# An embedding and interaction network: dense features and later weights loaded behind the first blocks' slots, one look-up batch fewer in tile 0, and the last block's halves one after the other

## The chip, the cores and the metric

The kernel runs on one core of one Trainium2 chip. The metric is device time in microseconds (us) of one execution. TensorE, VectorE (DVE), ScalarE (ACT), GpSimd (POOL) and SyncE (SP) each run their own list of instructions in order and wait for one another by semaphores. DMAs are issued here by SP, ScalarE and GpSimd.

## What is computed

For each of 2048 samples, 39 ids pick one row of 16 numbers from each of 39 tables (1000 to 125000 rows). A compressed interaction network of two layers follows, and then a small dense network:

```python
e = jnp.stack([tbl_0[ids[:, 0]], ...], axis=1)          # 2048 x 39 x 16
for W in (W0, W1):                                       # both give 128 maps
    z = jnp.einsum('bmd,bnd->bdmn', X0, Xi)              # X0 = e, Xi = e, then the layer before
    Xi = jnp.einsum('bdp,po->bod', z.reshape(...), W)
z = sum over d of both layers' maps                      # 2048 x 256
h = relu(concat([z, dense_ctx]) @ W_top1 + b_top1)       # 272 -> 512
h = relu(h @ W_top2 + b_top2)                            # 512 -> 256
y = h @ W_top3
```

## The kernel before

The batch is cut into 16 tiles of 128 samples, a tile into two blocks, a block into two halves (chunks) of 32 samples, each 512 columns of (sample, dimension). So there are 32 blocks and 64 chunks.

**Embeddings.** 21 of the 39 tables are small. A *look-up batch* finds 3 or 4 fields of a tile in them without a gather: ScalarE takes the distance of each id to a row number (`take_distance`, line 396, from ids that SP has broadcast to all partitions with `load_wide`, line 326), VectorE makes a mask of it (line 599), TensorE multiplies table by mask (line 710), and VectorE picks and sums (lines 612, 619). `TILE_BATCHES = [6, 2] + [2] * 14` says how many batches each tile has; tile 0 looks up all 21 fields so, the others 8. What is left is gathered by GpSimd with one indirect DMA per field (line 379), 18 for tile 0 and 31 for each other, in the order of the tiles and as far ahead as four buffers of `emb` allow.

**Rows and slots.** ScalarE repeats a tile's embeddings three times over the partitions of `rows` (`repeat_rows`, lines 407 and 413; it waits for the tile's gathers and look-ups), TensorE turns them (line 695), ScalarE copies them to `cols` (line 436). SP then copies rotated pieces of `cols` into three slots (`rotate`, line 307, ten DMAs) and `left_in` (line 315, six DMAs), once per block. ScalarE also writes `rows` to DRAM and reads them back turned (`write_rows`, `read_rows`, lines 419 and 427), from which `fill_diagonal` makes `diag` (line 458).

**A block** has 12 steps, six pairs of slots for each of two halves. VectorE multiplies a pair (line 582, four buffers), TensorE sums it with the first layer's weights into `cin1_ps[half]` (`cin1`, line 725); the leftover pairs come as one product for both halves (lines 590, 736). Before, the halves alternate: step s is pair s // 2 of half s % 2. After the block ScalarE copies both halves to `x1_sb` (`store_x1`, line 443). In the next block TensorE sums *moments* of each half with `diag` (`sum_moments`, line 749, at steps 4 and 9) and ScalarE stores them (`store_moments`, line 449), which must be done before the next sum. The second layer (`cin2`, line 762) runs three fields at a time between the steps of the following tile. After the last block nothing is left to stand between: the two last sums, the dense products (line 858), 39 fields of the second layer, and the dense network of the last 256 samples.

**The dense features** are loaded with the top weights' last rows into a corner of `moments`, and split into three bfloat16 parts: ScalarE rounds (lines 502, 504), VectorE subtracts (line 635), in five pieces per round, at steps counted over the blocks (`DENSE_ROUND_AT`, `DENSE_REST_AT`).

**The order** of every engine is written out by hand: each has a loop over blocks and steps, and the tables of step numbers at the top of the file say what stands at which step. SP's list starts with ids, wide ids, tables and pair weights, then has the second layer's weights (`w1`), the dense features and the later layers' weights, and then the blocks.

## Time and profile before

| | |
|---|---|
| time, median of 3 runs | 808.88 us (807.21 to 810.32) |
| profiled execution | 806.71 us, its span 804.9 us |
| TensorE | 748.4 us busy, 93% of the span |
| VectorE, ScalarE, GpSimd | 364.3, 300.3 and 499.9 us busy |
| mean granted clock of TensorE | 0.985 of full speed |
| gathers | 483, line 379, from 3.9 us to 650.5 us |

Line numbers (L725) are those of the kernel before. Names are the program's, with buffer numbers left out: `w_sb` stands for `w0_sb` and `w1_sb`, `cin_ps` for both `cin1_ps`, `x_sb` for `x1_sb`. A time such as 34.71 is counted from the start of the span. What a row gives as the reason of idle time is what ended it.

### The profile page before, as it was taken

To read this page: it belongs to the slowest core of one execution; us is meant where nothing else is said; L and a number is where in the kernel's file an instruction comes from. 1 tells how busy PE (TensorE), PEld (TensorE's weight loads), DVE (VectorE), ACT (ScalarE), POOL (GpSimd) and SP (SyncE) were. 2 spreads that over 40 slices of the span, in tenths; PEclk is the share of its full clock that TensorE was granted. 3 is DMA by queue.
4 is the path that set the end of the run, shared out by engine and by line. 5 is a ranking of instruction groups with operands and counts; after the bars stand their busy time and mean duration, and the time that the engine had idled before them with its cause. 6 is when DMAs were issued, how large, how long until landed. Compare 5 with 4: busy or idle time off the path is not lost.

```text
span 804.9 us, 18492 instructions
## 1 busy us (share of the span) xinstructions
PE 748.4 (93%) x7738; PEld 708.4 (88%) x7738; DVE 364.3 (45%) x546; ACT 300.3 (37%) x444; POOL 499.9 (62%) x487
## 2 busy tenths in 40 slices
PE   3546999999999999999999999999999999999988
PEld 2546999999999999999999999999999999999977
DVE  4525564545444454445445454445445444534310
ACT  1323463432426252342525243252615334152221
POOL 6777777777777777777777777777777720000000
PEclk9978999999999999999999999999999999999999
DMA  8795767475663746475573737566483745436000
GB/s 203 285 145 132 127 159 130 135 128 147 91 171 42 188 80 141 119 112 161 61 190 50 160 98 128 148 78 177 47 192 78 126 132 108 130 48 170 20 2 0
DMA packets 114344, 97.39 MB, mean 121 GB/s; under 512 B 81191, under 2 KB 89439, under 8 KB 114006
## 3 DMA queue, kind: packets, MB, share of 16 engines
q1 hardware_dynamic: 32758, 82.01, 36.1%
q10 hardware_dynamic: 66048, 10.23, 12.5%
q0 software_dynamic: 15456, 3.99, 6.6%
q8 instruction: 61, 1.00, 0.5%
q14 instruction: 21, 0.17, 0.1%
HBM read 26.03 MB, written 5.12 MB: 39 GB/s over the span
## 4 chain that ended last, share of the span: by engine, by line
PE 79%; ACT 9%; DMA 4%; SPq 3%; issue 2%; ACTq 1%; DVE 1%; DVEq 0%
PE cin_ps L725 37%; PE cin_bank L762 14%; PE mom_ps L749 8%; ACT rows L413 6%; PE cin_ps L736 4%; PE turn_bank L778 3%; PE turn_bank L787 3%; PE turn_bank L710 3%; PE turn_bank L695 3%; DMA slots<-in_looked_ids 2%; SPq L307 2%; DMA slots<-cols 1%; ACT cols L436 1%; ACT distance L396 1%; PE turn_bank L794 1%
## 5 line engine op out<-in xcount | busy, mean ns | idle before, releaser
L379 POOL DMA_INDIRECT emb<-in_tbl,ids_sb x483 | 499.7, 1035 | 150.4 <-issue 146.9
L725 PE MATMUL cin_ps<-w_sb,pairs 128*128 128x128 f32 x3072 | 396.8, 278 | 15.8 <-DVE pairs L582 15.8
L725 PEld LDWEIGHTS cin_ps<-w_sb,pairs 128*128 128x128 f32 x3072 | 369.6, 194 | 25.3 <-issue 12.0
L582 DVE TENSOR_TENSOR pairs<-cols,slots 128x512 f32<-128x512 f32 x192 | 131.9, 691 | 228.4 <-PE cin_ps L725 169.4
L582 DVE TENSOR_TENSOR pairs<-slots 128x512 f32<-128x512 f32 x192 | 131.2, 690 | 145.1 <-PE cin_ps L725 144.2
L449 ACT COPY moments<-mom_ps 128x1280 f32<-128x1280 f32 x64 | 78.5, 1226 | 260.0 <-PE mom_ps L749 252.7
L762 PE MATMUL cin_bank<-moments,w_sb 128*128 128x128 f32 x1248 | 175.3, 278 | 0.0
L762 PEld LDWEIGHTS cin_bank<-moments,w_sb 128*128 128x128 f32 x1248 | 155.9, 193 | 3.1
L749 PE MATMUL mom_ps<-diag,x_sb 32*128 32x80 f32 x2048 | 72.5, 278 | 1.5 <-ACT moments L449 1.5
L749 PEld LDWEIGHTS mom_ps<-diag,x_sb 32*128 32x128 f32 x2048 | 62.9, 186 | 9.2 <-issue 1.6
L443 ACT COPY x_sb<-cin_ps 128x512 f32<-128x512 f32 x64 | 37.6, 587 | 80.9 <-PE cin_ps L725 80.9
L413 ACT COPY rows<-emb 128x468 f32<-128x468 f32 x64 | 60.7, 1002 | 0.0
L695 PE MATMUL turn_bank<-ident_sb,rows 128*128 128x128 f32 x240 | 37.5, 279 | 12.7 <-ACT cols L436 12.4
L710 PE MATMUL turn_bank<-looked_sb,high_hot 125*128 125x128 f32 x240 | 33.7, 286 | 11.8 <-DMA looked_sb<-in_looked_tables 11.1
L436 ACT COPY cols<-turn_bank 128x512 f32<-128x512 f32 x60 | 35.2, 586 | 21.6 <-PE turn_bank L695 11.8
L695 PEld LDWEIGHTS turn_bank<-ident_sb,rows 128*128 128x128 f32 x240 | 27.8, 143 | 15.8 <-ACT cols L436 15.3
L710 PEld LDWEIGHTS turn_bank<-looked_sb,high_hot 125*128 125x128 f32 x240 | 30.8, 201 | 12.1 <-DMA looked_sb<-in_looked_tables 11.1
L736 PE MATMUL cin_ps<-w_sb,left 56*128 56x128 f32 x512 | 38.1, 289 | 0.0
L619 DVE TENSOR_REDUCE emb<-chosen 128x64 f32<-128x512 f32 (+1 forms) x36 | 36.8, 1023 | 1.2
L736 PEld LDWEIGHTS cin_ps<-w_sb,left 56*128 56x128 f32 x512 | 31.9, 191 | 2.7 <-issue 0.2
L476 ACT ACTIVATE hid_sb<-turn_bank,bias_sb 128x256 f32<-128x256 f32 x29 | 12.2, 471 | 46.8 <-PE turn_bank L779 44.5
L778 PE MATMUL turn_bank<-res_sb,top1a_sb 128*128 128x256 f32 x112 | 28.1, 380 | 0.0
(76 smaller groups left out, 297.7 us busy)
## 6 DMA issues: line engine op xcount, KB each, us to landing
slots<-cols SPq DMA_DIRECT2D x224, 156.0 KB
slots<-cols SPq DMA_DIRECT2D x64, 200.0 KB
wide_ids<-in_looked_ids SPq DMA_DIRECT2D x32, 256.0 KB
emb<-in_tbl,ids_sb POOLq DMA_INDIRECT x483
left_in<-cols SPq DMA_DIRECT2D x64, 112.0 KB
turned_rows<-rows ACTq DMA_DIRECT2D x16, 312.0 KB
x0t<-turned_rows ACTq DMA_DIRECT2D x16, 312.0 KB
left_in<-cols SPq DMA_DIRECT2D x64, 78.0 KB
```

The lines of the kernel that those rows point to most:

```text
L379: pool.indirect_dma_start(out=emb[:, s % 2, t, f * DIM:(f + 1) * DIM], out_offset=None, in_=tables[f], in_offset=bass.IndirectOffsetOnAxis ...
L413: nc.scalar.copy(rows[:, dims, :ROWS].rearrange("p d (a m) -> p d a m", a=PARTS), by_dim[:, dims].unsqueeze(2).to_broadcast([P, TURN, PART ...
L436: nc.scalar.copy(dst, turned_ps.rearrange("p d b -> p b d")).then_inc(cols_done, 1)
L449: nc.scalar.copy(dst.rearrange("p m (j h b) -> p m j h b", j=SUBS, h=STRIPS), mom_ps[:, :, :SUBS * MOM].rearrange("p h (j b m) -> p m j h ...
L582: nc.vector.tensor_tensor(pairs[:, n % PAIR_BUFS, :], slot[x], slot[y], ALU.mult).then_inc(pairs_done, 1)
L695: last = nc.tensor.transpose(turned_ps[:, i, :], rows[:, quarter * TURN + i, :], ident_sb[:, :])
L710: last = mm(look_to[:, f * size:(f + 1) * size], high_hot[:HIGH, f * TILE:(f + 1) * TILE], table[:, at:at + size], start=True, stop=True)
L725: last = mm(cin1_ps[half][:, j * OUT:(j + 1) * OUT], pairs[:, n % PAIR_BUFS, j * P:(j + 1) * P], w0_sb[:, group, :], start=(group == 0 and ...
L736: last = mm(cin1_ps[half][:, j * OUT:(j + 1) * OUT], left[at, j * P:(j + 1) * P], w0_sb[at, GROUPS, :], start=False, stop=False, skip_grou ...
L749: last = mm(mom_ps[:, h, j * MOM:(j + 1) * MOM], x1_sb[strip, chunk % HALVES, j * OUT:(j + 1) * OUT], diag[strip, chunk % TILE_CHUNKS * SU ...
L762: last = mm(cin2_ps, w1_sb[:, m, :], moments[:, tile % 2, m, :], start=(m == 0), stop=(m == FIELDS - 1))
L778: mm(top_ps[:, j, :], top1a_sb[:, i, o:o + P], res_sb[:, i, :], start=(i == 0), stop=False)
```

## The change

- `TILE_BATCHES` starts with 5: tile 0 looks up 18 fields and gathers 21. `load_wide`, `take_distance`, mask, products and `choose` of the sixth batch fall away. `bank_free` loses entries that were not used.
- SP loads the dense features and their mask after the copies of block 0 (`load_dense`), and `w1`, the top weights and biases after those of block 1 (`load_layers`). The first round of the dense features moves from step 4 to step 8 of block 0, the first subtraction and the second round follow.
- The last block takes all six pairs of half 0 and then those of half 1. Its moments of the block before stand at steps 2 and 5, `fill_diagonal` at step 0, the leftover product at step 4 and its sums at step 6, the copy of half 0 after step 8 (ScalarE), and the sum of its moments (chunk 62) at step 9. Only chunk 63 is left behind the block.

```diff
--- before.py
+++ after.py
@@ -84,17 +84,19 @@
 LOW, LOW_1250 = 8, 10
 TENTH, TENTH_SHIFT = 6554, 16
 LOOK_BATCHES = ((0, 4, LOW), (4, 4, LOW), (8, 4, LOW), (12, 3, LOW_1250), (15, 3, LOW_1250), (18, 3, LOW_1250))
-TILE_BATCHES = [6, 2] + [2] * (TILES - 2)
+TILE_BATCHES = [5, 2] + [2] * (TILES - 2)
 LOOKED_FIELDS = [sum(count for _, count, _ in LOOK_BATCHES[:n]) for n in TILE_BATCHES]
 GATHERED = [(FIELDS - n) * 16 for n in LOOKED_FIELDS]
 DENSE_PIECES = 5
-DENSE_ROUND_AT = (4, STEPS + 6, 2 * STEPS + 5)
-DENSE_REST_AT = (STEPS + 1, 2 * STEPS + 3)
+DENSE_ROUND_AT = (8, STEPS + 7, 2 * STEPS + 5)
+DENSE_REST_AT = (STEPS + 5, 2 * STEPS + 3)
 
 DISTANCE_AT, HOT_AT, LOOK_AT, CHOOSE_AT = (2, 8), (7, 12), (7, 17), (11, 21)
 MOMENTS_AT = (4, 9)
 LEFT_AT = 9
 LEFT_PRODUCT_AT = 8
+LAST_MOMENTS_AT = (2, 5)
+LAST_PRODUCT_AT, LAST_HALF_AT = 4, 9
 MASKS_AT = 3
 ROWS_AT = (0, 0, 1, 2)
 TURNS_AT = 2
@@ -104,6 +106,25 @@
 CIN2_AT = 11
 CIN2_STEP = 3
 RESULT_AT = 0
+
+
+def order_of(block):
+
+
+    if block < BLOCKS - 1:
+        return [(step // HALVES, step % HALVES) for step in range(STEPS)]
+    return [(group, half) for half in range(HALVES) for group in range(GROUPS)]
+
+
+def moments_at(block):
+
+
+    return LAST_MOMENTS_AT if block == BLOCKS - 1 else MOMENTS_AT
+
+
+def left_at(block):
+
+    return GROUPS if block == BLOCKS - 1 else LEFT_AT
 
 
 def batches_before(tile):
@@ -223,7 +244,7 @@
         mom_banks = [mom_ps[:, h, :] for h in range(STRIPS)]
         first_look_ps = [turn_bank[:, :], cin1_ps[0][:, :], cin1_ps[1][:, :], cin2_bank[:, :], *mom_banks[2:]]
         second_look_ps = [turn_bank[:, :], cin2_bank[:, :], *mom_banks[2:], turn_bank[:, :]]
-        bank_free = (1, 4, 5, 6, 7)
+        bank_free = (1, 4)
         first_turn_ps = [bank.rearrange("p (d b) -> p d b", b=TILE) for bank in (cin1_ps[0][:, :], cin1_ps[1][:, :], *mom_banks[:2])]
         MOM = STRIP_SAMPLES * MOMENTS
         top_halves = [top_ps[:, j, :] for j in range(2)]
@@ -343,12 +364,17 @@
             sp.dma_start(pair_raw[:, :, :, :], pair_w).then_inc(pair_loaded, 16)
             for i in range(TILE_BATCHES[1]):
                 load_wide(1, i)
-            sp.dma_start(w1_sb[:, :, :], w1).then_inc(w1_loaded, 16)
-            sp.dma_start(dense_mask_sb[:, :, :], dense_mask).then_inc(dense_loaded, 16)
-            sp.dma_start(dense_raw, dense_w).then_inc(dense_loaded, 16)
-            for dst, src in ((top1a_sb, w_top1a), (top2_sb, w_top2), (top3_sb, w_top3),
-                             (bias1_sb, b_top1), (bias2_sb, b_top2)):
-                sp.dma_start(dst.ap(), src).then_inc(top_loaded, 16)
+            def load_dense():
+
+                sp.dma_start(dense_mask_sb[:, :, :], dense_mask).then_inc(dense_loaded, 16)
+                sp.dma_start(dense_raw, dense_w).then_inc(dense_loaded, 16)
+
+            def load_layers():
+
+                sp.dma_start(w1_sb[:, :, :], w1).then_inc(w1_loaded, 16)
+                for dst, src in ((top1a_sb, w_top1a), (top2_sb, w_top2), (top3_sb, w_top3),
+                                 (bias1_sb, b_top1), (bias2_sb, b_top2)):
+                    sp.dma_start(dst.ap(), src).then_inc(top_loaded, 16)
 
             def store_y(s):
 
@@ -363,6 +389,10 @@
                     for i in range(2):
                         load_wide(tile_of(block) + 2, i)
                 rotate(block)
+                if block == 0:
+                    load_dense()
+                if block == 1:
+                    load_layers()
             store_y(N_SUPER - 2)
             store_y(N_SUPER - 1)
             sp.wait_ge(y_stored, 16 * N_SUPER)
@@ -437,7 +467,8 @@
 
             def store_x1(block, half):
                 chunk = HALVES * block + half
-                act.wait_ge(pairs_used, STEPS * block + STEPS - HALVES + half + 1)
+                act.wait_ge(pairs_used, STEPS * block + order_of(block).index((GROUPS - 1, half)) + 1)
+                act.wait_ge(left_used, block + 1)
 
                 at_least(act, mom_sum, STRIPS * (chunk - 1))
                 nc.scalar.copy(x1_sb[:, half, :], cin1_ps[half][:, :]).then_inc(x1_done, 1)
@@ -519,11 +550,11 @@
                             store_cols(following, step - TURNS_AT, turn_ps)
                         if step == READ_AT:
                             read_rows(following)
-                    if odd and step == MASKS_AT:
+                    if odd and step == (0 if block == BLOCKS - 1 else MASKS_AT):
                         for i in range(STRIP_SAMPLES):
                             fill_diagonal(tile, i)
-                    if step in MOMENTS_AT and block:
-                        store_moments(HALVES * (block - 1) + MOMENTS_AT.index(step))
+                    if step in moments_at(block) and block:
+                        store_moments(HALVES * (block - 1) + moments_at(block).index(step))
                     if block == 0 and step == FIRST_WRITE_AT:
                         write_rows(0)
                     if block == 0 and step == FIRST_READ_AT:
@@ -537,7 +568,11 @@
                     if top_step(block, step):
                         s, which = top_step(block, step)
                         TOP_STEPS[which](s)
-                for half in range(HALVES):
+                    if block == BLOCKS - 1 and step == LAST_HALF_AT - 1:
+                        store_x1(block, 0)
+                    if block == BLOCKS - 1 and step == LAST_HALF_AT:
+                        store_moments(CHUNKS - 2)
+                for half in range(1 if block == BLOCKS - 1 else 0, HALVES):
                     store_x1(block, half)
 
             act.wait_ge(look_loaded, 32)
@@ -552,11 +587,9 @@
             act.wait_ge(const_loaded, 32)
             for block in range(BLOCKS):
                 run_block(block)
-            for chunk in range(CHUNKS - HALVES, CHUNKS):
-                store_moments(chunk)
-                if chunk == CHUNKS - HALVES:
-                    store_sums(TILES - 2)
-                    store_cin2(TILES - 2)
+            store_sums(TILES - 2)
+            store_cin2(TILES - 2)
+            store_moments(CHUNKS - 1)
             store_sums(TILES - 1)
             store_cin2(TILES - 1)
             hidden1(N_SUPER - 1, 0, end_hidden1[:2])
@@ -568,7 +601,7 @@
         def _(dve):
             def multiply(block, step):
                 n, b = STEPS * block + step, block % 2
-                group, half = step // HALVES, step % HALVES
+                group, half = order_of(block)[step]
                 x, y = SLOT_PAIRS[group]
                 slot = [base_of(block, half)] + [slots[:, b, u, half * COLS:(half + 1) * COLS] for u in range(SLOTS - 1)]
                 if step == 0:
@@ -674,7 +707,7 @@
             for block in range(BLOCKS):
                 for step in range(STEPS):
                     multiply(block, step)
-                    if step == LEFT_PRODUCT_AT:
+                    if step == (LAST_PRODUCT_AT if block == BLOCKS - 1 else LEFT_PRODUCT_AT):
                         multiply_left(block)
                     if batch_at(block, step, 3):
                         choose(*batch_at(block, step, 3), turn_bank[:, :])
@@ -714,7 +747,7 @@
             def cin1(block, step):
 
                 n = STEPS * block + step
-                group, half = step // HALVES, step % HALVES
+                group, half = order_of(block)[step]
                 pe.wait_ge(pairs_done, n + 1)
                 if group == 0:
 
@@ -823,9 +856,11 @@
                     if following and 0 <= step - TURNS_AT < QUARTERS:
                         turn_next(following, step - TURNS_AT)
                     cin1(block, step)
-                    if step in MOMENTS_AT and block:
-                        sum_moments(HALVES * (block - 1) + MOMENTS_AT.index(step))
-                    if step == LEFT_AT:
+                    if step in moments_at(block) and block:
+                        sum_moments(HALVES * (block - 1) + moments_at(block).index(step))
+                    if block == BLOCKS - 1 and step == LAST_HALF_AT:
+                        sum_moments(CHUNKS - 2)
+                    if step == left_at(block):
                         cin1_left(block)
                     if batch_at(block, step, 2):
                         following_tile, i = batch_at(block, step, 2)
@@ -847,8 +882,7 @@
 
                             pe.wait_ge(chosen_done, batches_before(tile + 1) + 1)
                         TOP_STEPS[which](s)
-            for chunk in range(CHUNKS - HALVES, CHUNKS):
-                sum_moments(chunk)
+            sum_moments(CHUNKS - 1)
 
             end = N_SUPER - 1
 
```

The order of SP's queue from the head into block 0, before: `w1_sb`, the dense loads and the top weights, then the ten copies to `slots` and the first of `left_in`.

```order
L326 DMA wide_ids<-in_looked_ids 128x512 x2
L346 DMA w_sb<-in_w 128x4992
L347 DMA dense_mask_sb<-in_dense_mask 128x4
L348 DMA moments<-in_dense_w 128x2560
L351 DMA top1a_sb<-in_w_top1a 128x1024
L351 DMA top_sb<-in_w_top 128x1024
L351 DMA top_sb<-in_w_top 128x2
L351 DMA bias_sb<-in_b_top 128x4
L351 DMA bias_sb<-in_b_top 128x2
L307 DMA slots<-cols 39x1024 x2
L307 DMA slots<-cols 50x1024
```

Now, from the last copy of block 0 on:

```order
L336 DMA left_in<-cols 17x512
L369 DMA dense_mask_sb<-in_dense_mask 128x4
L370 DMA moments<-in_dense_w 128x2560
L347 DMA wide_ids<-in_looked_ids 128x512 x2
L328 DMA slots<-cols 39x1024 x2
...
L336 DMA left_in<-cols 17x512
L374 DMA w_sb<-in_w 128x4992
L377 DMA top1a_sb<-in_w_top1a 128x1024
L377 DMA top_sb<-in_w_top 128x1024
```

So the dense features now stand between the copies of block 0 and block 1, and the weights between those of block 1 and block 2.

On ScalarE, block 0 up to the first rows of tile 1, before and now (casts of `moments` are the first round of the dense features, `x0t<-turned_rows` is `read_rows`):

```order
L419 DMA turned_rows<-rows 2048x1x39
L502 CAST moments<-moments 128x512 x5
L427 DMA x0t<-turned_rows 128x16x39
L443 COPY x_sb<-cin_ps 128x512 x2
L407 COPY rows<-emb 128x16x11
```

```order
L449 DMA turned_rows<-rows 2048x1x39
L533 CAST moments<-moments 128x512 x2
L457 DMA x0t<-turned_rows 128x16x39
L533 CAST moments<-moments 128x512 x2
L474 COPY x_sb<-cin_ps 128x512 x2
L437 COPY rows<-emb 128x16x11
L443 COPY rows<-emb 128x4x117 x2
L533 CAST moments<-moments 128x512
```

The first casts now stand behind a later load and ahead of the read of the turned rows; the fifth stands among the rows of tile 1.

On TensorE, the last steps of block 31, before and now, with buffer numbers:

```order
L749 MATMUL mom_ps<-diag,x1_sb 128x80 x16
L736 MATMUL cin1_ps0<-w0_sb,left 128x128
...
L725 MATMUL cin1_ps0<-w0_sb,pairs 128x128 x4
L762 MATMUL cin2_bank<-moments,w1_sb 128x128 x3
L725 MATMUL cin1_ps1<-w0_sb,pairs 128x128 x4
L762 MATMUL cin2_bank<-moments,w1_sb 128x128 x3
L749 MATMUL mom_ps<-diag,x1_sb 128x80 x32
L858 MATMUL turn_bank<-dense_sb 128x256
```

```order
L758 MATMUL cin1_ps1<-w0_sb,pairs 128x128 x4
L782 MATMUL mom_ps<-diag,x1_sb 128x80 x16
L795 MATMUL cin2_bank<-moments,w1_sb 128x128 x3
L758 MATMUL cin1_ps1<-w0_sb,pairs 128x128 x4
L795 MATMUL cin2_bank<-moments,w1_sb 128x128 x3
L758 MATMUL cin1_ps1<-w0_sb,pairs 128x128 x4
L795 MATMUL cin2_bank<-moments,w1_sb 128x128 x3
L782 MATMUL mom_ps<-diag,x1_sb 128x80 x16
L892 MATMUL turn_bank<-dense_sb 128x256
```

One of the two sums of moments that stood together at the end (x32) now stands two steps earlier.

## Rows read from the trace of the kernel before

**Rows 1.** The page, part 1: span, and busy time of TensorE.

```profile
span 804.9 us, 18492 instructions
PE 748.4 (93%) x7738; PEld 708.4 (88%) x7738; DVE 364.3 (45%) x546; ACT 300.3 (37%) x444; POOL 499.9 (62%) x487
```

**Rows 2.** The chain of waits, 0 to 120 us: start us, us, what.

```profile
5.25 19.06 DMA slots<-in_looked_ids
...
33.66 0.97 DVE emb L619
```

**Rows 3.** Timeline of VectorE: start us, us, line, operation, tiles, count [idle before <-releaser].

```profile
31.04 0.96 DVE L619 TENSOR_REDUCE emb<-chosen 128x48 f32<-128x480 f32 x1
...
65.49 0.69 DVE L590 TENSOR_TENSOR left<-left_in 128x512 f32<-128x512 f32 x1 [3.53 <-DMA left_in<-cols]
...
97.77 1.29 DVE L582 TENSOR_TENSOR pairs<-cols,slots 128x512 f32<-128x512 f32 x2 [1.48 <-DMA slots<-cols]
```

**Rows 4.** Timeline of ScalarE: where the rows of tiles 0 to 4 start.

```profile
34.71 0.50 ACT L407 COPY rows<-emb 128x176 f32<-128x176 f32 x1 [3.45 <-DVE emb L619]
...
74.37 0.50 ACT L407 COPY rows<-emb 128x176 f32<-128x176 f32 x1
...
112.82 0.50 ACT L407 COPY rows<-emb 128x176 f32<-128x176 f32 x1
...
154.71 0.50 ACT L407 COPY rows<-emb 128x176 f32<-128x176 f32 x1
...
200.45 0.49 ACT L407 COPY rows<-emb 128x176 f32<-128x176 f32 x1
```

**Rows 5.** Windows, gathers alone (line 379): stretch, length, busy (count), clock, DMA share, GB/s.

```profile
0.00:26.35 26.35, 17.22 (x18) 1.00 0.85 236
26.35:65.95 39.60, 30.16 (x31) 0.87 0.83 196
65.95:106.22 40.27, 30.84 (x31) 0.87 0.61 122
106.22:148.40 42.18, 32.73 (x31) 1.00 0.70 153
```

**Rows 6.** Timeline of GpSimd: gathers 21, 52, 83 and 114 of the stream.

```profile
29.12 0.94 POOL L379 DMA_INDIRECT emb<-in_tbl,ids_sb  x1 [0.30 <-issue]
...
69.15 0.94 POOL L379 DMA_INDIRECT emb<-in_tbl,ids_sb  x1 [0.30 <-issue]
...
109.00 1.25 POOL L379 DMA_INDIRECT emb<-in_tbl,ids_sb  x1 [0.30 <-issue]
...
151.25 0.95 POOL L379 DMA_INDIRECT emb<-in_tbl,ids_sb  x1 [0.30 <-issue]
```

**Rows 7.** DMA issues, 0 to 30 us: tensors, queue, count, KB, median us to landing.

```profile
w_sb<-in_w SPq DMA_DIRECT2D x1, 2496.0 KB, 18.5
moments<-in_dense_w SPq DMA_DIRECT2D x1, 1280.0 KB, 19.1
...
high_sb<-in_high_const SPq DMA_DIRECT2D x1, 1.0 KB, 2.8
```

**Rows 8.** Timeline of SP's queue: last of block 1's copies, first of block 2's.

```profile
67.98 4.54 SPq L315 DMA_DIRECT2D left_in<-cols  x6
...
87.49 10.10 SPq L307 DMA_DIRECT2D slots<-cols  x10
```

**Rows 9.** Windows, all engines, while the weights were moving (last column GB/s).

```profile
25.00:30.00 5.00, 3.87 (x12) 3.13 (x12) 3.84 (x6) 1.23 (x2) 3.78 (x5) 1.00 1.02 400
```

**Rows 10.** Timelines of TensorE and ScalarE at the end of the last block.

```profile
778.27 1.13 PE L749 MATMUL mom_ps<-diag,x_sb 32*128 32x80 f32 x32
780.91 1.13 PE L749 MATMUL mom_ps<-diag,x_sb 32*128 32x80 f32 x32 [1.51 <-ACT moments L449]
783.53 0.37 PE L858 MATMUL turn_bank<-dense_sb 128*128 128x256 bf16 x1 [1.49 <-ACT moments L449]
...
777.70 0.59 ACT L443 COPY x_sb<-cin_ps 128x512 f32<-128x512 f32 x1 [0.98 <-PE cin_ps L725]
```

## Prediction, before the changed kernel was run

> **What bounds the kernel now.** I read the page first. TensorE is busy for 748.4 of 804.9 us [rows 1], so only its idle time can be won: some at the head, some at the very end. The chain of waits tells of the head. One load of wide indices, issued at 5.25, holds the look-ups until 24.3, and the reduction that fills the last looked-up field begins at 33.66 [rows 2]. ScalarE then starts to repeat the rows of tile 0 at 34.71 [rows 4]. From there the slots are copied, multiplied and summed block by block.
>
> The second view is GpSimd's. Its gathers form one stream without a pause: 18 of tile 0 by 26.35, then 31 for each tile, which take 39.6, 40.3 and 42.2 us [rows 5]. Nothing on the chain waits for them. The reader should set the landing of each tile's last gather beside the start of its rows on ScalarE: this is slack that the chain does not show. ScalarE starts the rows of tiles 1, 2 and 3 at 74.37, 112.82 and 154.71, those of tile 4 at 200.45 [rows 4], each right behind the copy of the block before. From here on TensorE's work is dense, so a delay of rows delays everything after, and later tiles give nothing back.
>
> The third view is the end. After the last pair products, two sums of moments stand one behind the other, and the second waits for ScalarE to empty the banks of the first [rows 10].
>
> The parts are summed against the profiled execution, 806.71 us with a span of 804.92, so 1.79 lie around it. That execution is 2.2 below the median of the three runs, 808.88; I take the difference found and apply it to the median.
>
> **Part 1, five look-up batches in tile 0 instead of six: 2.6 us at the head.** The fifth batch's reduction ends at 31.04 + 0.96 = 32.00 [rows 3]. The sixth is gone. So the rows of tile 0 could start at 32.1 rather than 34.71: 2.6 us. They need gather 21 now. That is issued at 29.12 [rows 6]. The trace shows no landing for a gather; a load of 1 KB from SP lands 2.8 us after its issue [rows 7], and I take that for a gather as well. Bounds are 0.94 us, the issue itself [rows 6], and 4 us: this allows half as much again for sharing the engines, a choice of mine. So gather 21 lands at 31.9, about when it is wanted; the bounds cost nothing or 1 us of the 2.6.
>
> **Part 2, three more gathers: this takes the 2.6 back.** The stream is unbroken, so gather n stays where it was, and each tile's last is the third after the one that it had. Counting on from [rows 5], these are the gathers issued at 69.15, 109.00 and 151.25 [rows 6] for tiles 1, 2 and 3. With 2.8 us to land:
> tile 1: 72.0, rows wanted at 74.37: 2.4 us of room;
> tile 2: 111.8 against 112.82: 1.0 us;
> tile 3: 154.05 against 154.71: 0.7 us.
> After tile 3 the room grows, since tile 4's rows come 45.7 us later [rows 4] and 31 gathers take 42. So whatever the head wins, from tile 3 on the kernel can be at most **0.7 us** earlier. With 0.9 us for the landing the room is 2.6 us, with 4 us it is negative, minus 0.5. I take 0.7, from the nearest row.
>
> The gathers' own pace could shift with what VectorE does beside them. One is 0.94 us busy with 0.30 between, but one takes 1.25 [rows 6] and the average of a tile is up to 42.2/31 = 1.36 from start to start [rows 5]. The Trainium skill, *SBUF — State Buffer*, "Who interferes with whom", says that a VectorE instruction with two SBUF inputs holds up a GpSimd instruction that reads SBUF; the products here are such ones, and the stretched gather agrees. As the same products run in every tile, I leave the pace; one or two stretched gathers more or fewer move the cap by 0.3 to 0.6 us.
>
> **Part 3, the loads moved.** *Out of the head.* The late wide-index load was issued at 5.25 [rows 2] and the weights behind it in SP's order. They can only have slowed it by sharing the engines: I take nothing; the bound is the 2.8 us of the 1 KB load on one side and the 19.06 of the row on the other, and all of it falls under the cap of part 2.
> *Dense features behind the first block's slots.* SP issues them at about 57.6 - 2.6 = 55. 1280 KB is 1.31 MB: at the 196 GB/s that moved from 26 to 66 us [rows 5] it is 6.7 us, at the 400 GB/s of the weights [rows 9] 3.3. They stand behind the left-over rows, which VectorE waits for until 65.49 in the run before [rows 3], and ahead of block 1's slots. ScalarE waits for them at step 8 of block 0, ahead of its read of the transposed rows and of the copies of block 0's sums. They land at 62.9 + 3.3 to 6.7 = 66 to 70, and then come four casts, each about as long as a copy of that size, 0.59 [rows 10]: done by 69 to 72. Two such copies stand ahead of tile 1's rows, so they begin at about 72.9 and are wanted at 70.3. So this is hidden or costs up to 2 us, within the 2.4 us that tile 1 would otherwise wait for gathers less what it has won; I take 0, since the cap of 0.7 bites later. The fifth cast now stands among the rows of tile 1, 0.6 us, and is covered in the same way.
> *First-layer and top weights behind block 1's slots.* SP issues the last of block 1's by 67.98 + 4.54 = 72.5 and the first of block 2's at 87.49 [rows 8]: 15 us of nothing, in which 6 issues fit (ten take 10.1). Their data are 2496 KB [rows 7] and twice 512 KB, 3.6 MB: 9 us at 400 GB/s and 18 at 196. From 71 that ends at 80 to 89, and block 2's slots are issued at about 85.5. I take the early half, since these are long rows, as in the stretch that moved 400 GB/s: cost 0.
> The Trainium skill, *DMA: Bandwidth & Descriptors*, "Queues, rings and completion order", speaks against this edit: on a DMA engine the descriptors of one issuing queue are taken in ring order. By that rule whatever of the weights is left at 85.5 is paid by block 2's slots in full.
>
> **Part 4, the last block.** The half-0 products now come first, so moments of chunk 62 are summed inside the block. TensorE does the same work, and the pause between the last two sums goes: in the run before it starts the first of them at 778.27, the second at 780.91 and the dense products at 783.53 [rows 10], 2.6 us for each, of which 1.13 are its own work. After the change one sum stands among the products, so all that follows comes 1.1 us later than 778.27: the second sum starts at 779.4, and 2.6 us behind it, at 782.0, the dense products: **1.5 us** sooner. The sum also needs ScalarE's copy of the last products; before it ran from 777.70 for 0.59 [rows 10] and so ended just as TensorE came to the sum, beside three fields of the second layer, and so it will again. Bounds: 1.2 if the copy is not quite hidden, 1.5 at best; zero if a wait arises earlier in the block, where VectorE needs the third slot two steps sooner. I see no such wait, since no later work stands in SP's queue and that block's slots are issued while block 30 runs.
>
> **Sum.** 0.7 + 1.5 = 2.2 us: 806.7 - 2.2 = 804.5 for the profiled execution, and 808.88 - 2.2 = **806.7 us** for the median. 0.5% of the time is 4.0 us, about what a measurement of this kernel can tell from no change; I forecast no change.
>
> **Rivals.**
> *A, the head's win gets through.* Gathers land sooner than I think, or their pace rises when weights do not share the DMA engines. For it: no wait for a gather is seen anywhere. Against it: gather 114 cannot land before its issue ends at 152.2, so at most 2.5 us pass. 2.5 + 1.5 = 4.0: 804.9 us.
> *B, the weights stand in block 2's way* (slower). TensorE already ran dry there: VectorE waits for a slot until 97.77 [rows 3]. If the weights land as late as they did in the head, 18.5 us after issue [rows 7], that is 90 for the first layer and about 95 with the rest behind it. Block 2's slots are issued from 85 on and would move from about 87. Every us after 87 is then added; 8 late, less the 2.6 that the head won, is 5.4 later at block 2, and less 1.5 at the end 3.9: 812.8 us. Half of that, 1.9, is 810.8. It decides from the point where the weights end after 87. For it: the copies of slots need the whole queue. Against it: almost nothing else moves between 72.5 and 87.5.
> *C, ScalarE is held by the dense features.* If they land 19 us after issue, as in the head [rows 7], that is 74 to 75, the sums of block 0 are copied by 78 and tile 1's rows start 3 to 4 us late: 3.0 - 1.5 = 1.5 slower, 810.4.
> *D, the last block gains nothing*, because of a new wait in its first half: 808.2.
>
> **Chances.** Forecast 0.60, A 0.15, B 0.10, C 0.08, D 0.07. The range takes the forecast with its bounds (cap minus 0.5 to 2.6, end 1.2 to 1.5: 804.8 to 808.2), A, and the light half of B and C; with a median of three that itself scatters by 1.5 us: 803.6 to 810.2. Faster by over 0.5%: most of A with favourable scatter and some of the forecast, 0.14. Slower by over 0.5%: the heavy half of B, 0.04. Within: 0.82.
>
> **What would show it.** Right: the rows of tile 0 start near 32.1; those of tile 3 near 154, with ScalarE now idle ahead of them for the first time in tiles 1 to 3, and then the same spacing to the end; the dense products of the end within 1.5 us of 781.3, and no pause between two sums of moments. Wrong: tile 3's rows at 152.5 or sooner (A), TensorE idle for over 2 us at the start of block 2 with slots landing after 99 (B), or ScalarE idle ahead of a cast in block 0 until 73 or later (C).

## The result, and the profile after

The changed kernel takes 816.5 us (median of 4 executions, 813.17 to 817.67), the kernel before 808.05 beside it (805.6 to 810.32): ratio **1.0094**, interval 1.0064 to 1.0125. It is slower by 0.9%, where 806.7 us and no change were forecast.

The profiled execution took 813.17 us with a span of 811.4, 6.5 more than before. The medians are 8.4 apart: the profiled execution is the shortest of the four, and the rest is not in the trace. The first view is the page, parts 1 and 4:

```profile
span 811.4 us, 18476 instructions
...
PE 749.2 (92%) x7732; PEld 709.9 (87%) x7732; DVE 363.0 (45%) x543; ACT 299.4 (37%) x443; POOL 502.2 (62%) x490
...
PE 76%; ACT 9%; POOL 6%; issue 4%; DMA 2%; ACTq 1%; SPq 1%; DVE 0%
```

TensorE is 0.8 us busier than before [rows 1], so over the whole span most of the 6.5 us is idle time. GpSimd is on the chain of waits with 6%. The chain shows where it leaves again:

```profile
53.25 0.94 POOL emb L409
54.50 1.20 POOL emb L409
56.00 0.94 POOL emb L409
57.25 1.28 POOL emb L409
58.84 1.41 POOL emb L409
60.56 1.43 POOL emb L409
...
71.27 6.58 DMA emb<-in_tbl,ids_sb
```

This is the stream of gathers and then the landing of gather 52, the last of tile 1. It is issued at 71.27, not 69.15 [rows 6]. Of these 2.1 us, 1.35 stood already at gather 21, which is issued at 30.47 instead of 29.12 (gather 2 took 1.85 us instead of 0.95); the rest came up later, the gathers above that took up to 1.43 us among it. Gather 52 then needs 6.58 us to land. ScalarE's timeline shows what hangs on it (line numbers here are 21 to 34 higher than before):

```profile
32.94 0.48 ACT L437 COPY rows<-emb 128x176 f32<-128x176 f32 x1 [6.65 <-DMA emb<-in_tbl,ids_sb]
...
63.03 0.62 ACT L533 CAST moments<-moments 128x512 bf16<-128x512 f32 x1 [22.42 <-DMA moments<-in_dense_w]
63.04 0.40 ACTq L457 DMA_DIRECT2D x0t<-turned_rows  x1
63.55 1.65 ACT L533 CAST moments<-moments 128x512 bf16<-128x512 f32 x3
65.39 0.58 ACT L474 COPY x_sb<-cin_ps 128x512 f32<-128x512 f32 x1 [0.19 <-PE cin_ps L758]
...
77.87 0.48 ACT L437 COPY rows<-emb 128x176 f32<-128x176 f32 x1 [11.00 <-DMA emb<-in_tbl,ids_sb]
...
83.07 0.53 ACTq L449 DMA_DIRECT2D turned_rows<-rows  x1
...
95.48 0.37 ACTq L457 DMA_DIRECT2D x0t<-turned_rows  x1
95.95 0.62 ACT L533 CAST moments<-moments 128x512 bf16<-128x512 f32 x1 [3.29 <-DMA turned_rows<-rows]
```

The head went well: rows of tile 0 start 1.8 us sooner than in [rows 4]. ScalarE then stands 22.42 us at the first cast of the dense features, with the read of tile 0's turned rows (x0t) behind it. Block 0 is finished soon all the same (its sums are copied at 65.39), but this is worth nothing here: rows of tile 1 start at 77.87, 3.5 us later than before, after 11.00 us of idle ScalarE. VectorE, SP's queue and the second layer's weights (`w1`, which the prediction calls the first-layer weights) in the same stretch:

```profile
103.45 1.29 DVE L615 TENSOR_TENSOR pairs<-cols,slots 128x512 f32<-128x512 f32 x2 [3.85 <-DMA slots<-cols]
```

```profile
73.44 0.42 SPq L374 DMA_DIRECT2D w_sb<-in_w  x1
...
91.54 8.47 SPq L328 DMA_DIRECT2D slots<-cols  x8
```

```profile
w_sb<-in_w SPq DMA_DIRECT2D x1, 2496.0 KB, 16.8
```

These weights landed 16.8 us after 73.44, at 90.3, just before block 2's first slots are issued at 91.54. Set beside [rows 3, 4, 8], the loss up to tile 2 adds up: 3.5 at rows of tile 1; from there to block 2's first slots 13.67 against 13.12, so 0.6; from the slots to the products that need the third slot 11.91 against 10.28, so 1.6; from these to rows of tile 2, at 120.05, 16.60 against 15.05, so 1.5. Together 7.2 us. Rows of tiles 3 and 4 keep it (161.9, 207.6). The end gives 0.7 back.

The last 1.5 us are the clock. Windows of all engines (stretch, length, then TensorE, its weight loads, VectorE, ScalarE, GpSimd, clock, DMA share, GB/s) for this last stretch, after and then before:

```profile
103.45:120.05 16.60, 15.85 (x175) 15.33 (x176) 14.12 (x22) 6.11 (x10) 12.86 (x13) 0.90 0.67 178
```

```profile
97.77:112.82 15.05, 14.30 (x175) 13.77 (x176) 12.93 (x20) 6.12 (x10) 11.70 (x12) 1.00 0.59 164
```

The same 175 products of TensorE took 15.85 us instead of 14.30, and its idle time was 0.75 us in both. What came before it, after and then before:

```profile
70.00:80.00 10.00, 4.30 (x19) 4.14 (x20) 3.94 (x7) 2.13 (x3) 7.87 (x8) 0.68 1.01 254
80.00:90.00 10.00, 7.89 (x71) 7.40 (x70) 4.26 (x8) 6.42 (x11) 7.56 (x9) 0.63 1.08 260
```

```profile
70.00:80.00 10.00, 7.27 (x54) 6.70 (x50) 7.70 (x12) 6.10 (x9) 7.56 (x9) 0.84 0.23 60
80.00:90.00 10.00, 9.64 (x96) 9.44 (x97) 4.65 (x8) 6.78 (x11) 7.75 (x8) 0.84 0.74 63
```

Read the last three columns: where the DMA engines had rested (share 0.23) they are full now. TensorE worked 4.30 of 10 us from 70 to 80 and was then granted 0.63 from 80 to 90, where it had 0.84. Its two levels are 1.2 and 2.4 GHz, 0.5 and 1.00 in these columns, so such a mean is a mixture of the two.

### The profile page after: what moved, and what is told of

Same layout as the page of the kernel before. It is cut to its first block, busy times and chain, and to the rows that moved or that the text cites. A ratio compares the mean times of both kernels' runs of the same rounds, so it can differ in the third digit from the quotient of the medians.

```text
span 811.4 us, 18476 instructions
## 1 busy us (share of the span) xinstructions
PE 749.2 (92%) x7732; PEld 709.9 (87%) x7732; DVE 363.0 (45%) x543; ACT 299.4 (37%) x443; POOL 502.2 (62%) x490
## 4 chain that ended last, share of the span: by engine, by line
PE 76%; ACT 9%; POOL 6%; issue 4%; DMA 2%; ACTq 1%; SPq 1%; DVE 0%
PE cin_ps L758 36%; PE cin_bank L795 14%; PE mom_ps L782 8%; ACT rows L443 7%; POOL emb L409 6%; PE cin_ps L769 4%; PE turn_bank L811 3%; PE turn_bank L820 3%; PE turn_bank L743 3%; PE turn_bank L728 3%; ACT cols L466 1%; ACT distance L426 1%; ACTq L449 1%; PE turn_bank L827 1%; DMA slots<-cols 1%
```

## The experiments

Three ideas compete. *Gathers*: three more gathers make rows of tile 1 late. *Slots*: rival B of the prediction, the weights take the time of the DMA engines from block 2's slots. *Starving*: while the weights move, transfers of short packets (gathers, tile 0's turned rows being read, tile 1's being written) come late, and ScalarE, which waits in order, passes this on.

Each ratio is to the kernel before, measured beside the run, with its 95% interval. The kernel before had a median of 808.49 us beside e1 to e4, 806.57 beside e5 to e8 and 807.12 beside e9 to e12, so ratios are to be compared and not medians. The last two columns are from one profiled execution, in us from the start of the span; it was the shortest of its run in the change, e2, e3, e6 and e11, and the longest in e12 (810.42). "Moved" is what stands behind the first blocks' slots, the other loads stand in the head; every kernel but before has the new last block.

| run | batches | moved | median us | ratio | rows of tile 1 | rows of tile 2 |
|---|---|---|---|---|---|---|
| before | 6 | none | 808.05 | | 74.4 | 112.8 |
| the change | 5 | all | 816.5 | 1.0094 (1.0064 to 1.0125) | 77.9 | 120.0 |
| e1 | 6 | none | 806.42 | 0.9972 (0.9957 to 0.9987) | 75.3 | 113.2 |
| e2 | 5 | none | 807.81 | 0.9993 (0.998 to 1.0006) | 75.6 | 113.9 |
| e3 | 6 | all | 818.17 | 1.0119 (1.0098 to 1.0141) | 73.7 | 124.1 |
| e4 | 5 | dense | 809.13 | 1.0008 (0.9994 to 1.0023) | 77.5 | 116.8 |
| e5 | 5 | second layer, top | 808.72 | 1.0023 (1.001 to 1.0036) | 76.8 | 115.7 |
| e6 | 6 | all; read early | 820.46 | 1.0187 (1.0163 to 1.0211) | 73.1 | 123.9 |
| e7 | 6 | as e6, top behind block 3 | 809.25 | 1.0044 (1.0021 to 1.0068) | 73.3 | 114.8 |
| e8 | 5 | all; second layer in five loads | 812.29 | 1.006 (1.0036 to 1.0085) | 76.8 | 119.7 |
| e9 | 6 | second layer | 807.45 | 1.0004 (0.999 to 1.0018) | 74.0 | 114.3 |
| e10 | 6 | top | 805.26 | 0.9984 (0.9969 to 1.0) | 73.8 | 112.1 |
| e11 | 6 | second layer, paced | 807.83 | 1.0019 (1.0004 to 1.0035) | 73.3 | 114.6 |
| e12 | 6 | top, behind block 3 | 805.38 | 0.998 (0.9967 to 0.9993) | 75.6 | 115.2 |

### One part at a time (e1 to e5)

**e1, the last block alone**, with all loads in the head and six batches.

```diff
-TILE_BATCHES = [5, 2] + [2] * (TILES - 2)
-DENSE_ROUND_AT = (8, STEPS + 7, 2 * STEPS + 5)
-DENSE_REST_AT = (STEPS + 5, 2 * STEPS + 3)
+TILE_BATCHES = [6, 2] + [2] * (TILES - 2)
+DENSE_ROUND_AT = (4, STEPS + 6, 2 * STEPS + 5)
+DENSE_REST_AT = (STEPS + 1, 2 * STEPS + 3)
...
+            load_layers()
+            load_dense()
+            load_top()
```

> The changed kernel with six look-up batches in tile 0 and all loads in the head, as before: only the last block's order is left of the change. Every theory says the same here: in the changed kernel the stretch from block 31's first products to the dense products was 1.1 us shorter and what follows 0.35 us longer, so 0.7 to 0.8 us under the kernel before, with tile 3's rows still at about 154.7. If it is 1.5 us or more faster, the end was masked by something else in the changed kernel.

0.9972: the last block gives 2.3 us in the median (the interval goes from 1.1 to 3.5), more than the 0.7 to 0.8 that were expected. e1 is faster than both kernels. In its profile the dense products start 74.6 us behind the rows of tile 15, against 75.6 before: 1.0 us won. Behind them the same 78 products took another time, at another clock. TensorE, e1, then the change:

```profile
782.91 0.27 PE L895 MATMUL turn_bank<-dense_sb 128*128 128x256 bf16 x1 [1.51 <-ACT moments L483]
...
783.35 8.87 PE L798 MATMUL cin_bank<-moments,w_sb 128*128 128x128 f32 x78
```

```profile
789.66 0.27 PE L892 MATMUL turn_bank<-dense_sb 128*128 128x256 bf16 x1 [1.51 <-ACT moments L480]
...
790.09 10.50 PE L795 MATMUL cin_bank<-moments,w_sb 128*128 128x128 f32 x78
```

**e2, e1 with five batches** (`TILE_BATCHES` as in the change).

> The last block's order and five look-up batches in tile 0, all loads in the head. Theory W (the weights loaded behind block 1's slots did the harm): gather 52 lands by 73, tile 1's rows start by 74, tile 3's at 154.0 to 154.7, and the kernel is 0.8 to 1.5 us under the one before. Rival G (three more gathers ahead of each tile are what costs, whatever the loads): tile 1's rows start at 77 or later and the kernel is 4 to 6 us slower than before.

Neither theory's mark was met: rows of tile 1 start at 75.6, and the kernel is as fast as the one before. The saving of 2.6 us does not show: 0.21% more than e1. With the loads in the head, rows of tile 0 start at 35.6 and wait for gather 21, which landed 6.14 us after its issue at 29.44.

**e3, all loads moved, six batches** (only `TILE_BATCHES` differs from the change).

> The last block's order and all loads moved, but six look-up batches in tile 0, so three gathers fewer. Theory W: gather 49 lands by about 70, ahead of the weights, so tile 1's rows start at 70 to 71; but block 2's slots still meet the weights, and tile 2's rows start at 110 to 114: between 4 us faster and 1 slower than before. Rival G: the gathers were all of the harm, tile 2's rows at 108.5 and the kernel 4 to 5 us faster. If tile 1's rows still start at 77 the dense features or the weights hold ScalarE in another way.

It is slower than either theory allowed: 1.5% more than e1, and no faster than with five batches (the intervals overlap). Rows of tile 1 start *earlier* than before, at 73.7. So *gathers* holds for tile 1: with all loads moved, the three gathers are 4.2 us there (77.9 against 73.7). And a second, larger loss lies behind tile 1. ScalarE and TensorE, e3:

```profile
63.48 0.41 ACTq L457 DMA_DIRECT2D x0t<-turned_rows  x1
...
92.11 1.52 ACT L489 ACTIVATE diag<-x0t,mask_sb 128x624 f32<-128x624 f32 x2 [10.28 <-DMA x0t<-turned_rows]
```

```profile
93.77 1.58 PE L782 MATMUL mom_ps<-diag,x_sb 32*128 32x80 f32 x24 [8.30 <-ACT diag L489]
```

312 KB of turned rows, asked for at 63.48, were not there before 92.11. By 73, about when the weights were sent (71.85), 1489 of their 2048 packets had gone through; the last ones came late. DMA by queue, e3, 76 to 81 us (packets, MB, share; q10 is ScalarE's, q1 SP's, q0 GpSimd's), then 84 to 87:

```profile
q1 hardware_dynamic: 110, 1.67, 91.6%
q0 software_dynamic: 75, 0.02, 2.0%
...
q10 hardware_dynamic: 51, 0.01, 1.1%
```

```profile
q10 hardware_dynamic: 1469, 0.23, 62.6%
q1 hardware_dynamic: 490, 0.40, 41.2%
```

From 78.89 on the write of tile 1's turned rows stands in the same queue. In 79 to 82, e3, and then in the same time of the kernel before, where that write was issued at 79.15 and no weights moved:

```profile
q1 hardware_dynamic: 83, 0.99, 84.7%
...
q10 hardware_dynamic: 12, 0.00, 0.4%
```

```profile
q10 hardware_dynamic: 1638, 0.26, 74.3%
```

While the weights moved, ScalarE's queue got 51 packets through in 5 us; when most of them had gone, 1469 in 3 us. This is what starving looks like. The Trainium skill, *DMA: Bandwidth & Descriptors*, "Queues, rings and completion order", says that each DMA engine takes turns between queues, one packet at a time: by that a queue of short packets gets few bytes beside long ones, which agrees in direction. It is not the whole, as turns of one for one would give both queues as many packets, and here 12 of q10 stand beside 83 of q1.

**e4, only the dense features moved**, and **e5, only the layers' weights moved**, both with five batches.

```diff
 e4
+            load_layers()
+            load_top()
...
-                if block == 1:
-                    load_layers()
```

```diff
 e5
-DENSE_ROUND_AT = (8, STEPS + 7, 2 * STEPS + 5)
-DENSE_REST_AT = (STEPS + 5, 2 * STEPS + 3)
+DENSE_ROUND_AT = (4, STEPS + 6, 2 * STEPS + 5)
+DENSE_REST_AT = (STEPS + 1, 2 * STEPS + 3)
...
+            load_dense()
...
-                if block == 0:
-                    load_dense()
```

> The changed kernel, but the second layer's weights and the top weights are loaded in the head as before; only the dense features stand behind block 0's slots. Theory W: gather 52 lands within 3 us of its issue, tile 1's rows start at 72 to 74, tile 3's at 154 to 155, and the kernel is 0.5 to 1.5 us faster than before. Rival D (the dense features, which hold ScalarE's casts and stand ahead of block 1's slots): tile 1's rows start at 77 or later and it stays 4 to 7 us slower.

> The changed kernel, but the dense features are loaded in the head with their old steps; only the second layer's and the top weights stand behind block 1's slots. Theory S (while the weights' rows of 19968 bytes are served, small packets of other queues hardly get a turn): gather 52, issued at 70 to 71, lands 5 us or more later, tile 1's rows start at 76 to 78, tile 2's at 117 to 120, and the kernel is 0.4 to 0.9% slower than before. Rival D (the dense features in their new place make half of the harm): within 0.2% of before.

e4 missed both of its marks. Its weights are loaded in the head, and still rows of tile 1 start at 77.5, since gather 52, issued at 70.17, takes even longer to land than in the change. The chain of waits and the windows, e4:

```profile
70.17 7.35 DMA emb<-in_tbl,ids_sb
```

```profile
70.00:78.00 8.00, 3.32 (x15) 3.32 (x16) 3.19 (x5) 1.56 (x5) 6.00 (x7) 0.70 0.99 185
```

So the weights are not what makes the landing long: 7.35 us here against 6.58 in the change. The engines are full in this stretch without them, at a share of 0.99. In e7 and e11 below, the last gather of tile 1 is issued at 66.14 and 66.40 and takes 7.2 and 6.85 us, where the weights are sent from 73.24 and 71.38 on. In e5 gather 52 took 7.86 us, as *starving* forecast, but rows of tile 2 (115.7) and the ratio came out better than *starving* had them.

Alone the moves cost little against e2: dense 0.15% (the intervals overlap), layers 0.30%. With the last block (-0.28%) and the batch (+0.21%) the parts sum to 0.38%. The change has 0.94%: **0.56%, or 4.5 us, appear only when both are moved.** The intervals of the four ratios behind this figure together leave it uncertain by some 0.4%. The two moves are not independent in time either: in e5 SP sends the weights at 68.51 and they land at 84.8, in the change at 73.44 and 90.3. Whether this shift makes the joint part was not tested.

### What the joint part is (e6 to e8)

**e6, e3 with tile 0's turned rows read at step 7**, ahead of the casts. **e7, e6 with the top weights behind block 3.**

```diff
-FIRST_WRITE_AT, FIRST_READ_AT = 2, 10
+FIRST_WRITE_AT, FIRST_READ_AT = 2, 7
 e7 also
+                if block == 3:
+                    load_top()
```

> As the run with six batches and all loads moved (818 us), with one number changed: ScalarE's first read of the turned rows at step 7 of block 0, ahead of the wait for the dense features, not step 10 behind it. Theory S: that read is done before the weights start, the diagonal of tile 0 is filled at about 82 instead of 92, TensorE's wait of 8.3 us goes, tile 2's rows start at 113 to 117 instead of 124, and the kernel takes 807 to 812 us. If the read's place is not the cause, tile 2's rows stay at 122 or later.

> The same, and the top weights and biases (1 MB in rows of 4096 bytes) behind block 3's slots, the second layer's weights alone behind block 1's. Theory S and theory W: block 2's slots and the write of tile 1's rows find the engines free 2 to 3 us sooner, tile 2's rows start 0 to 3 us sooner than in the run beside it, and the kernel is 0 to 0.4% faster than that one. If tile 2's rows reach 109 to 110 the kernel beats the one before by 0.5%.

e6 does what was meant: the read is issued at 49.74 and the masks are made at 80.79, without a wait. Yet it is slower than e3 (1.0187 against 1.0119), where 807 to 812 us were expected. So the late read is not *the* cause. ScalarE and TensorE, e6:

```profile
78.42 0.52 ACTq L449 DMA_DIRECT2D turned_rows<-rows  x1
...
80.79 1.52 ACT L489 ACTIVATE diag<-x0t,mask_sb 128x624 f32<-128x624 f32 x2
...
102.09 0.37 ACTq L457 DMA_DIRECT2D x0t<-turned_rows  x1
102.55 0.62 ACT L533 CAST moments<-moments 128x512 bf16<-128x512 f32 x1 [15.99 <-DMA turned_rows<-rows]
```

```profile
106.48 1.84 PE L758 MATMUL cin_ps<-w_sb,pairs 128*128 128x128 f32 x7 [12.80 <-ACT x_sb L474]
```

Now the *write* of tile 1's turned rows is late: issued at 78.42, landed at 102.09, 23.7 us. ScalarE stands at the read behind it, and behind that stand the copies of block 1's sums, for which TensorE waits 12.80 us. ScalarE's queue, 78 to 91 us, e6:

```profile
q10 hardware_dynamic: 1932, 0.30, 20.8%
```

The weights, sent at 75.00, had landed at 89.5, and by 91 most of the write's 2048 packets were through; the last of them took until 102.09 beside block 2's slots. So the weights can account for the write's slow start, but not for all of its lateness. Without the top weights in that stretch, e7 has 13.3 us for the same write (78.59 to 91.87), 5.60 us of idle ScalarE instead of 15.99, and 1.0044. In the change it is 12.4 us, with 3.29 idle. In e1 the write is out of the way after 9.1 us at most. So one cover failing uncovers the next: a different transfer of short packets is late in e3 and in e6, and in both ScalarE's order makes a wait of TensorE of it.

**e8, the change with the second layer's weights in five loads**, rows of 4096 B instead of 19968.

```diff
-                sp.dma_start(w1_sb[:, :, :], w1).then_inc(w1_loaded, 16)
+                for m in range(0, FIELDS, 8):
+                    sp.dma_start(w1_sb[:, m:min(m + 8, FIELDS), :], w1[:, m:min(m + 8, FIELDS), :]).then_inc(w1_loaded, 16)
...
-                        pe.wait_ge(w1_loaded, 16)
+                        pe.wait_ge(w1_loaded, 5 * 16)
```

> The changed kernel, the second layer's weights loaded as five DMAs of 8 fields (rows of 4096 bytes, the last 3584) instead of one with rows of 19968, in the same place, same bytes. Theory S, packets take turns: gather 52 lands within 3 to 4 us instead of 6.6, tile 1's rows start at 75 or before instead of 77.9, the write of tile 1's rows lands by 90 instead of 95.5, and the kernel takes 809 to 813 instead of 816.5. Rival V (the volume on the engines does it, whatever the rows' length): tile 1's rows stay at 77 to 78 and the time at 815 to 818.

1.006 against 1.0094, with intervals that overlap: inconclusive. The time lies where *starving* had it (809 to 813), but the marks in the trace do not: gather 52 lands 6.74 us after its issue and rows of tile 1 start at 76.8, not by 75, and rows of tile 2 gain 0.3 us. If the row length does something, it is not most of it.

### Which load, and how it is sent (e9 to e12)

All with six batches and dense features in the head. e11 also has TensorE wait for five loads of `w1`, as e8 does.

```diff
 e9: load_dense() and load_top() in the head
 e10: load_layers() and load_dense() in the head
+                if block == 1:
+                    load_top()
 e11: e9 with
+                for m in range(0, FIELDS, 8):
+                    sp.wait_ge(pairs_done, STEPS + 1 + m // 4)
+                    sp.dma_start(w1_sb[:, m:min(m + 8, FIELDS), :], w1[:, m:min(m + 8, FIELDS), :]).then_inc(w1_loaded, 16)
 e12: e10 with
+                if block == 3:
+                    load_top()
```

> e1 (six batches, last block's order) with w1_sb alone, 2.5 MB in rows of 19968 B, behind block 1's slots; dense features and top weights in the head. Starving (the long rows keep the short packets of the fourteenth to last gathers of tile 1 and of tile 1's turned rows waiting): the harm of the run with both moved stays almost whole, rows of tile 2 at 115 to 118 us, ratio to before 0.999 to 1.004. Bytes alone (each moved megabyte costs the same): 2.5 of 3.5 MB, ratio about 1.000. Neither (the top weights do it): 0.997 like e1.

> e1 with the top layers' weights alone, 1 MB in rows of 4096 B, behind block 1's slots. Starving by long rows: little harm, rows of tile 1 at 75 to 76 us and of tile 2 at 113 to 114, ratio 0.997 to 0.999. If it is the place and not the row length: the last gather of tile 1 lands over 2 us late, ratio 1.000 to 1.002.

> e9 with w1_sb as five loads of 8 fields (512 KB each, rows of 4096 B), each sent only when VectorE has made two more products of block 1 (about 3.5 us apart). Starving by a burst: with the loads spread thin, the last gather of tile 1 lands within 3.5 us of its issue and its turned rows are stored within 9 us; rows of tile 2 at 113 to 114.5, ratio 0.997 to 0.999, clearly under e9. If the same bytes cost the same however they are sent: the ratio of e9 within 0.1%.

> e1 with the top layers' weights behind block 3's slots, w1_sb and dense features in the head. By my reading the loads in the head cost nothing there: ratio 0.997 like e1, within 0.1%. If the head's DMA share is what sets rows of tile 1, its 1 MB (2.6 us at 400 GB/s) less shows as up to 0.3% : 0.994. It is the version that could beat e1.

e9: the second layer's weights alone cost 0.32% against e1, with rows of tile 2 at 114.3, just ahead of what starving gave (115 to 118); its ratio fits both theories. e10: the top weights alone cost nothing that can be told (0.9984). e11 **missed**: paced, the weights should have cost clearly less than in e9. It gave 1.0019 against 1.0004, with intervals that overlap. Its write of turned rows took 10.7 us, that of e9 at most 9.9, so nothing was there to be relieved. No sign is left that a single moved load pays for coming as a burst. e12 gives 0.998: taking 1 MB out of the head wins nothing over e1, as I had read it.

## Why the prediction was wrong

**Part 1, right in size.** Rows of tile 0 were forecast for 32.1 and started at 32.94, waiting 6.65 us for gather 21, issued at 30.47 instead of 29.12 [rows 6]. It landed 2.5 us after its issue, near the 2.8 that were taken, with the engines' share at 0.10 from 28 to 34. The fields were ready even sooner than forecast. VectorE, the last reduction:

```profile
28.70 0.96 DVE L652 TENSOR_REDUCE emb<-chosen 128x48 f32<-128x480 f32 x1
```

So at 29.66, not at 32.00, as the late wide-index load landed 2.4 us sooner with the other loads gone. I had taken nothing for that. It is lost in the wait for the gather.

**Part 2, right in kind, wrong in place and size.** The gathers cap the head's win, but already at tile 1. Two terms failed. "Gather n stays where it was": gather 52 came 2.1 us later. "2.8 us to land", taken from a load of 1 KB on idle engines: it took 6.58, beyond my bound of 4. So 72.0 became 77.85, and room of 2.4 us became a loss of 3.5. The 2.8 is near the truth where the engines rest, and wrong where block 1's copies fill them: 7.35 us in e4, with no weights moving. So the long landing does not depend on the weights of part 3, and by any landing that was seen at this place (6.58 to 7.86 us) a gather issued at 69.15 is there at 75.7 or later, not by 74.37. The Trainium skill, *DMA: Bandwidth & Descriptors*, "Anatomy of one DMA — SWDGE (gpsimd) path", gives about 2 us and a small share for the bytes; the trace has 6.58 here with the engines' share at 1.01, and the measurement decides. Tiles 2 and 3, where I saw the cap, never waited for a gather.

**Part 3 is the step that failed most.** Both of its moves were put at 0. Against e2, which differs from the change only in where the loads and the dense casts stand, they cost 1.01%, or 8.2 us; against e1, with six batches, e3 lost 1.47%. "I take the early half ... cost 0": the weights landed at 90.3, 16.8 us after issue and not 9, though DMA moved 254 and 260 GB/s in all. The bandwidth of an empty stretch, 400 GB/s [rows 9], was taken for one in which gathers, turned rows and slots move too. I also asked only whether *slots* would come late (rival B), not what else lands between 70 and 95 and who waits in order behind it: the gathers of tile 1, the turned rows read and written, with ScalarE behind each. For the dense features I looked at the casts' own end. They were done by 65.2, sooner than my 69 to 72, so rival C fell (ScalarE idle to 63.0, not 74). What they moved was the read queued behind the cast, from about 50 to 63.04; the prediction names it and gives it no price. In the change nobody waits for it (the masks are made at 85.92 without a wait), in e3 ScalarE waits 10.28 us.

**Part 4, about right.** Forecast 1.5 us (1.2 to 1.5). Up to the dense products e1 shows 1.0, in the median 2.3. In the profiled executions another 0.9 us lies in the 78 products behind the pause, with the clock at its upper level in e1 and mixed before. One execution of each does not show whether the medians differ by it. No wait arose, so D fell.

**The rivals.** B had the sign, with 3.9 us in its heavy case, and its mark of slots awaited after 99 came true (103.45). Its mechanism did not: the weights had landed at 90.3, before block 2's slots were issued at 91.54. SP's queue moved 12 packets from 88 to 91.5. What now lay beside these slots was the read of tile 1's turned rows, issued at 95.48 instead of 87.78 behind its late write; that it delayed them is argued from the times, not tested. In the change block 2's slots explain 1.6 us of the loss, and tile 1's rows, which waited for the gather, 3.5. B was given 0.10; a chance for "two small delays in the same stretch, one behind the other" was missing altogether. The whole slow side had 0.18 with B and C, and 0.04 beyond 0.5%, too little, since the forecast rested on four covers of 1 to 3 us in one stretch.

**What is shown and what stays open.** Shown: the fifth batch wins nothing once three gathers replace it; the last gather of tile 1 takes about 7 us to land with or without the weights beside it; the layers' weights alone cost 0.3%, the dense features alone too little to tell; both moved cost some 0.6% more together with five batches, give or take 0.4%, and e3 stands 1.5% above e1 with six; in e3 and e6 a late short-packet transfer and ScalarE's order hold TensorE for 8.3 and 12.8 us. Open: how the joint part divides between the hold at the dense casts and the bytes themselves. Leaving the loads where the change puts them, with the first casts one block later, would tell it apart; this was not tried.

## What to carry to other kernels

A stretch in which the DMA engines rest is no free room: list every transfer that lands in it, the small ones too, and for each who waits and what is queued behind that waiting instruction. Price a landing by a row from a stretch that is as full as the new one, not from an empty one. When several covers of 1 to 3 us lie in one stretch, test them one by one and then together, as here the parts sum to 0.4% and the whole costs 0.9%.

## What the runs showed of the hardware that I had not expected

312 KB in 2048 short packets took from at most 8.6 us (before) to 23.7 us (e6) to be written, and up to 28.6 us to be read (e3); in e6 and e3 loads of 3.6 MB moved beside them for part of that time. A gather landed 2.5 us after its issue where the DMA engines' share was 0.10 (gather 21 of the change), 6.14 us after it with the loads in the head (e2), and 7.35 us after it at a share of 0.99 that block 1's copies and turned rows made, without any load of weights (e4).

Behind the same pause of 1.5 us near the end, 78 products took 8.87 (e1, e2, e3), 9.79 (before) or 10.50 us (the change, e12). All but the kernel before have the same end, so this does not go by the edit of the last block. In the windows of the 11 us from about there, the granted clock was 1.00 in e1 and 0.84 in the change:

```profile
781.00:792.00 11.00, 9.49 (x98) 9.33 (x95) 0.00 (x0) 1.52 (x2) 0.00 (x0) 1.00 0.01 1
```

```profile
789.40:800.40 11.00, 10.74 (x82) 10.74 (x83) 0.00 (x0) 0.41 (x2) 0.00 (x0) 0.84 0.01 1
```

That is 1.6 us, as much as the edit of the last block was forecast to win.
